# A transformer layer on one core: the trip of the weights' maxima moves into the even slot, and the FFN weights' preparation moves to other bodies

## The chip, the cores and the metric

The kernel runs on one core of a Trainium2 chip. Its engines are TensorE (PE in the profile, its weight loads PEld), VectorE (DVE), ScalarE (ACT), GpSimd (POOL) and SyncE (SP), which here only issues the DMAs. The metric is the device time of one execution in microseconds (us); a smaller one is better.

## The reference

One pre-norm layer in float32 on x of shape 4 x 1024 x 256: attention with 16 heads of 128, then a gated FFN of width 704 whose weights are rounded to -1, 0 and 1.

```python
def reference(x, w_qkv, w_out, w1, w2, w3):
    n = layernorm(x)
    q, k, v = split_heads(n @ w_qkv)                 # 16 heads of 128
    attn = softmax((q @ k.T) * 128 ** -0.5)          # 1024 x 1024 for each head and batch
    x = x + merge_heads(attn @ v) @ w_out
    n = layernorm(x)
    ...
    ternary = lambda w: clip(round(w / (mean(abs(w)) + 1e-8)), -1, 1)
    hidden = sigmoid(n @ ternary(w1).T) * (n @ ternary(w2).T)
    return x + hidden @ ternary(w3).T
```

## The kernel before

**Slots and bodies.** Attention goes over 4 batches x 16 heads x 2 chunks of 512 queries: 128 chunks. One chunk is one slot. Four slots (r = 0 to 3, which are two heads) make a body, and `bodies` runs 32 of them: the first and the last are written out apart (`first=True`, `last=True`), the others are hardware loops. r = 0 and 2 are the even slots, 1 and 3 the odd ones. Each slot has four steps, i = 0 to 3, one for each tile of 128 queries. All engines run the same slots and steps, each in its own fixed order, and semaphores tie them together.

**A step on each engine.** TensorE computes one score tile of the next chunk (`score_tile`, L468, 6 matmuls into one of two PSUM tiles `s_ps`) and one quarter of probabilities times v of this or the last chunk (`pv_part`, L484). In steps 0 and 1 it adds one unit of the next head's q or k (`kq_unit`, L446; q in even slots, k in odd ones), in step 2 a unit of v (`v_unit`, L458), in step 3 the output projection (`out_unit`, L496, two times 6 matmuls); in slot 2 the transposes of a LayerNorm tile follow (L601). VectorE takes the score tile's row maxima (`maximum`, L1043 and L1045). ScalarE then computes the exponential (L699) and its float16 high part (L708), GpSimd the low part (L402), and SP issues a transposing DMA for each part (`turn_high` L281, `turn_low` L285, `p_hl` to `pT`).

**VectorE's queue.** Besides the maxima it holds the low parts of q, k (`kq_low`, L1019), v (`v_low`, L1024) and the attention output (`o_low`, L1050), the row scales (L1056, L1058), the sums into `acc` (`add_out`, L1068, at step 0 for the slot before), a LayerNorm cut into small steps (`norm_step`), and the scaling of the weights. TensorE waits on several of these: `out_unit` in step 3 for `kq_low` of step 2 (semaphore `kq_lo`) and for `o_low`, `kq_unit` of step 0 for `add_out` (`acc_a`), the transposes of slot 2 for `v_low`.

**The weights of a head.** Every even slot begins on SP with the loads of a head's weights (`raw_load` L274, `raw_wo` L278). At step 3 of that slot VectorE reduces them to the largest magnitude in each partition (`w_maximum`: L921 for w_out, L923 for w_qkv). At the start of the odd slot SP writes these columns to DRAM (`values_out`, L290, `rows<-cst`), and after step 0's transposes it reads them back to all partitions (`values_in`, L293, `stage<-rows`, into `spread`). At step 1 of the odd slot VectorE waits for that and reduces across (`w_scale` with m = 0, `across`, L928); m = 1 and 2 follow in step 2 (L897, L902) and m = 3 in step 3 (L944). In the next even slot ScalarE and VectorE split the scaled weights into two float16 parts (`split_high` L717, `split_low` L1029).

**The FFN weights.** SP loads them at the end of the first body (`ffn_weights`). In the last body VectorE clears their padding (`pad`), ScalarE sums magnitudes in six passes (`magnitude`, L754), VectorE adds them (`magnitudes`), their sums take a trip through DRAM in slot 2, and VectorE waits for it at step 9 of 16 (`thresholds`) and writes the ternary weights at steps 10 to 15 (`ternary`). The FFN follows the attention.

## Time and profile before

| | us |
|---|---|
| median of three runs | 2387.25 (2381.11 to 2394.55) |
| the profiled execution, whole | 2386.4 |
| its span, first to last instruction | 2384.6 |
| TensorE matmuls busy | 2177.7 (91%) |
| VectorE busy | 1830.3 (77%) |
| ScalarE busy | 1591.5 (67%) |
| GpSimd busy | 1104.7 (46%) |

Busy time is what the engine's instructions take; waits on semaphores and the issue of DMAs are not in it. The matmuls are pipelined, so that one group of them begins before the modelled end of the group before. Start to start is therefore the better measure of TensorE's pace.

### The profile page before, as it was taken

The numbers are of one execution on the slowest core, as the hardware profiler recorded it, in microseconds if no ns is written. First come the engines' busy times: TensorE is split into PE (matmuls) and PEld (weight loads), VectorE is DVE, ScalarE is ACT, GpSimd is POOL, SyncE is SP. The second block draws the span as 40 slices with busy tenths as digits, with TensorE's granted clock in tenths as the row PEclk, the third lists the DMA queues.
The fourth block names the chain that finished last, engine by engine and source line by source line (L and its number), as shares of the span: only waits on it lengthen the run. The fifth ranks groups of instructions, "written<-read, shape, count | busy, mean of one in ns | idle before, by whom it ended". The sixth has DMA issues, their size and how long they took to land.

```text
span 2384.6 us, 46721 instructions
## 1 busy us (share of the span) xinstructions
PE 2177.7 (91%) x13120; PEld 1155.4 (48%) x13120; DVE 1830.3 (77%) x4045; ACT 1591.5 (67%) x2293; POOL 1104.7 (46%) x527
## 2 busy tenths in 40 slices
PE   3889999999999999999999999999999999999699
PEld 2445444444554455444554454445444544444355
DVE  5657777887778887877787778777877787778676
ACT  2656766767676767776677667766676776667444
POOL 2544444545454445545454444544554554454300
PEclk9999999999999999999999999999999999999899
DMA  4878767777777777777777777777776777677401
GB/s 113 148 155 147 139 134 137 148 143 142 139 148 146 137 141 152 147 141 136 151 145 139 136 148 145 142 138 148 140 142 133 154 146 143 130 149 138 87 28 44
DMA packets 1172040, 322.89 MB, mean 135 GB/s; under 512 B 1095264, under 2 KB 1171360, under 8 KB 1172000
## 3 DMA queue, kind: packets, MB, share of 16 engines
q1 hardware_dynamic: 1172000, 322.40, 69.6%
q8 instruction: 20, 0.33, 0.1%
q14 instruction: 20, 0.16, 0.0%
HBM read 49.55 MB, written 4.26 MB: 23 GB/s over the span
## 4 chain that ended last, share of the span: by engine, by line
issue 53%; POOL 33%; PE 6%; DVE 3%; DMA 2%; ACT 1%; SPq 1%; POOLq 1%; DVEq 0%; ACTq 0%
POOL p_hl L402 33%; PE s_ps L617 2%; DMA stage<-rows 1%; PE o_ps L661 1%; PE u_ps L661 1%; PE s_ps L468 1%; DVE mx L1043 1%; PE o_ps L484 1%; ACT prob L699 1%; POOLq L401 1%; SPq L285 0%; DMA acc<-x 0%; ACT p_hl L708 0%; DVE stage L1246 0%; SPq L281 0%
## 5 line engine op out<-in xcount | busy, mean ns | idle before, releaser
L402 POOL TENSOR_TENSOR p_hl<-prob,p_hl 128x1024 f16<-128x1024 f32 x512 | 1090.6, 2130 | 1121.1 <-ACT p_hl L708 1102.9
L699 ACT ACTIVATE prob<-s_ps,nbias,cst 128x1024 f32<-128x1024 f32 x512 | 616.2, 1204 | 641.1 <-DVE nbias L1045 637.4
L468 PE MATMUL s_ps<-kT,qT 128*128 128x512 f16 x3072 | 757.4, 383 | 4.1 <-ACT prob L699 3.9
L484 PE MATMUL o_ps<-pT,v 128*128 128x512 f16 x3072 | 747.4, 379 | 4.9 <-DMA pT<-p_hl 4.9
L1043 DVE TENSOR_REDUCE mx<-s_ps 128x1 f32<-128x1024 f32 x512 | 623.2, 1217 | 119.0 <-PE s_ps L468 115.5
L708 ACT CAST p_hl<-prob 128x1024 f16<-128x1024 f32 x512 | 535.1, 1045 | 44.9 <-ACT prob L699 1.5
L484 PEld LDWEIGHTS o_ps<-pT,v 128*128 128x128 f16 x3072 | 300.8, 98 | 369.8 <-issue 9.9
L468 PEld LDWEIGHTS s_ps<-kT,qT 128*128 128x128 f16 x3072 | 298.0, 99 | 318.2 <-issue 15.2
L446 PE MATMUL u_ps<-xnT,w_hl 128*128 (+1 forms) x1518 | 370.8, 380 | 14.4 <-DVE acc L1068 8.1
L928 DVE TENSOR_REDUCE cst<-stage 128x2 f32<-128x256 f32 (+1 forms) x66 | 28.6, 433 | 341.2 <-DMA stage<-rows 341.2
L446 PEld LDWEIGHTS u_ps<-xnT,w_hl 128*128 128x128 f16 x1518 | 143.7, 98 | 210.1 <-issue 19.9
L496 PE MATMUL u_ps<-wo_hl,o_hl 128*128 128x256 f16 x768 | 109.5, 280 | 140.9 <-DVE kT L1019 125.1
L458 PEld LDWEIGHTS u_ps<-w_hl,xnT 128*128 (+1 forms) x3048 | 180.9, 98 | 30.0
L458 PE MATMUL u_ps<-w_hl,xnT 128*128 128x128 f16 x3048 | 190.9, 219 | 0.0
L496 PEld LDWEIGHTS u_ps<-wo_hl,o_hl 128*128 128x128 f16 x768 | 71.4, 99 | 194.5 <-DVE kT L1019 153.9
L1045 DVE TENSOR_SCALAR nbias<-mx,cst 128x1 f32<-128x1 f32 x512 | 109.6, 214 | 18.1
L496 PE MATMUL o_ps<-wo_hl,o_hl 128*128 128x256 f16 x768 | 112.2, 285 | 0.0
L1068 DVE SCALAR_TENSOR_TENSOR acc<-u_ps,rlm,acc 128x256 f32 (+1 forms) x256 | 111.0, 474 | 1.5 <-PE u_ps L496 1.1
L1068 DVE SCALAR_TENSOR_TENSOR acc<-o_ps,rlm,acc 128x256 f32 (+1 forms) x256 | 111.7, 478 | 0.0
L1029 DVE SCALAR_TENSOR_TENSOR w_hl<-w_raw,cst,w_hl 128x768 f16<-128x768 f32 x61 | 98.2, 1610 | 0.0
L699 ACT ACTIVATION_READ_ACCUMULATOR prob<-s_ps,nbias,cst 128x1 f32 x512 | 98.1, 192 | 0.0
L1019 DVE SCALAR_TENSOR_TENSOR kT<-u_ps,kT 128x512 f16<-128x512 f32 x127 | 87.5, 689 | 11.8 <-ACT kT L686 6.3
(106 smaller groups left out, 1649.9 us busy)
## 6 DMA issues: line engine op xcount, KB each, us to landing
w_raw<-w_qkv SPq DMA_DIRECT2D x132, 192.0 KB, 2.8
pT<-p_hl SPq DMA_TRANSPOSE x1024, 3.3
wo_raw<-w_out SPq DMA_DIRECT2D x64, 128.0 KB, 2.7
stage<-rows SPq DMA_DIRECT2D x64, 128.0 KB, 3.4
out<-acc SPq DMA_DIRECT2D x8, 512.0 KB, 2.9
acc<-x SPq DMA_DIRECT2D x1, 2944.0 KB, 13.5
acc<-x SPq DMA_DIRECT2D x1, 1152.0 KB, 9.0
rows<-cst SPq DMA_DIRECT2D x64, 1.0 KB, 3.3
```

What stands on the lines that cost most here:

```text
L402: nc.gpsimd.tensor_tensor(p_hl[:, i, LO, :], prob[:, i, :], p_hl[:, i, HI, :], ALU.subtract).then_inc(p_lo, 1)
L446: last = nc.tensor.matmul(bank[:, :], w_hl[:, par, a, k, which * HD:(which + 1) * HD], xnT[:, b, k, bass.ds(x0 + c * CH, CH)], start=n == ...
L458: last = nc.tensor.matmul(bank[:, j * HD:(j + 1) * HD], xnT[:, b, k, bass.ds(x0 + c * CH + j * P, P)], w_hl[:, par, a, k, 2 * HD:3 * HD], ...
L468: last = nc.tensor.matmul(s_ps[i % 2][:, half * CH:(half + 1) * CH], qT[:, par, a, c * CH + i * P:c * CH + (i + 1) * P], kT[:, par, b, hal ...
L484: mm = nc.tensor.matmul(o_ps[c_par][:, :], v[:, par, a, t * P:(t + 1) * P], pT[:, c_par, b, t, :], start=m == 0, stop=m == len(PV) - 1)
L496: last = nc.tensor.matmul(bank[:, j * D:(j + 1) * D], o_hl[:, a, i * P:(i + 1) * P], wo_hl[:, par, b, :], start=n == 0, stop=n == 2)
L699: nc.scalar.activation(prob[:, i, :], s_ps[i % 2][:, :], ACT.Exp, bias=nbias[:, c:c + 1], scale=col(EXP_SC + head_par), accum_out=rsum[:, ...
L708: nc.scalar.copy(p_hl[:, i, HI, :], prob[:, i, :]).then_inc(p_hi, 1)
L1029: nc.vector.scalar_tensor_tensor(out=w_hl[:, par, LO, :, :], in0=w_raw[:, par, :, :], scalar=col(W_MUL + 2 * par), in1=w_hl[:, par, HI, :, :],
L1043: nc.vector.reduce_max(mx[:, c:c + 1], s_ps[i % 2][:, :], X).then_inc(s_max, 1)
L1045: nc.vector.tensor_scalar(nbias[:, c:c + 1], mx[:, c:c + 1], col(EXP_NSC + head_par), LN_P, ALU.mult, ALU.add).then_inc(s_bias, 1)
L1068: last = nc.vector.scalar_tensor_tensor(out=acc[:, z], in0=bank[:, j * D:(j + 1) * D], scalar=rlm[:, RW * c_mod + t:RW * c_mod + t + 1], i ...
```

## The change

The maxima (`w_maximum`) move from step 3 to step 2 of the even slot. Their write to DRAM moves on SP from the start of the odd slot to the even slot, behind step 2's low transpose, and the read back from behind step 0 of the odd slot to behind step 3 of the even one. VectorE's four scaling steps, spread over steps 1 to 3 of the odd slot, now all stand in step 3 of it; the second half of `out_scale` moves to step 0 of the even slot. The FFN weights are loaded at the end of the first slot of the first body, cleared and summed in that body; the sums' trip stands at the start of the last body, with a space of its own (`sum_spread`); `thresholds` stands at step 4 of the last body and `ternary` at steps 5, 7, 9, 11, 13 and 15. The splits stay where they were.

```diff
--- before.py
+++ after.py
@@ -115,6 +115,7 @@
         neg16 = stage[:, 2 * KD * F + FT * D:2 * KD * F + FT * D + FT * D // 2].bitcast(F16)
 
         spread = stage[:, 6144 - 4 * P:6144]
+        sum_spread = stage[:, 6144 - 8 * P:6144 - 5 * P]
 
         pf = prob[:, :, :].rearrange("p b c -> p (b c)")
         sig = pf[:, 0:2 * CH].rearrange("p (s n) -> p s n", s=2)
@@ -289,8 +290,10 @@
                 n = columns.stop - columns.start
                 sp.dma_start(place.rearrange("(p j) -> p j", j=n), cst[:, columns]).then_inc(landed, 16)
 
-            def values_in(place, n, landed):
-                sp.dma_start(spread[:, 0:P * n], place[None, :].broadcast_to([P, P * n])).then_inc(landed, 16)
+            def values_in(place, n, landed, onto=spread):
+                sp.dma_start(onto[:, 0:P * n], place[None, :].broadcast_to([P, P * n])).then_inc(landed, 16)
+
+            sums = rows_of(0, 3)
 
             raw_load(0, 0)
             raw_load(1, 1)
@@ -334,10 +337,11 @@
                         continue
 
                     z, turn = 1 - r // 2, it + 1 + r // 2
-                    if r % 2 == 1:
-                        sp.wait_ge(ident_set, 1)
-                        sp.wait_ge(w_max, n + 3)
-                        values_out(rows_of(z, 2), both(W_MAX, z), max_out[z])
+                    if last and r == 0:
+                        sp.wait_ge(max_in[0], 16 * BODIES)
+                        sp.wait_ge(g_sum, 1)
+                        values_out(sums, slice(G_SUM, G_SUM + 3), sum_out)
+                    maxima = r % 2 == 0 and not (last and r == 2)
                     for i in range(CT):
 
                         pvs, tiles = sp.compute_val(g), sp.compute_val(4 * g + 5 + i)
@@ -351,17 +355,18 @@
                             sp.wait_ge(pv_done, pvs)
                         sp.wait_ge(p_lo, tiles)
                         turn_low((r + 1) % 2, i)
-                        if i == 0 and r % 2 == 1:
+                        if i == 2 and maxima:
+                            sp.wait_ge(ident_set, 1)
+                            sp.wait_ge(w_max, n + 3)
+                            values_out(rows_of(z, 2), both(W_MAX, z), max_out[z])
+                        if i == 3 and maxima:
                             sp.wait_ge(ident_set, 1)
                             sp.wait_ge(max_out[z], 16 * turn)
                             values_in(rows_of(z, 2), 2, max_in[z])
-                        if i == 0 and last and r == 2:
-                            sp.wait_ge(g_sum, 1)
-                            values_out(rows_of(1, 3), slice(G_SUM, G_SUM + 3), sum_out)
-                        if i == 1 and last and r == 2:
+                        if i == 0 and last and r == 0:
                             sp.wait_ge(sum_out, 16)
-                            values_in(rows_of(1, 3), 3, sum_in)
-                    if first and r == BODY - 1:
+                            values_in(sums, 3, sum_in, sum_spread)
+                    if first and r == 0:
                         ffn_weights()
 
             bodies(sp, body)
@@ -787,8 +792,8 @@
                             if not first:
                                 act.wait_ge(out_b, 2 * n - 2)
                             split_wo_high(par)
-                        if last and 1 <= CT * r + i < 7:
-                            magnitude(CT * r + i - 1)
+                        if first and 0 <= CT * r + i - 8 < 6:
+                            magnitude(CT * r + i - 8)
                         if not (last and r == BODY - 1):
                             exponential((r + 1) % BODY, i, (r + 1) // 2 % 2, 4 * g + 4 + i)
                             p_high(i, 4 * g + 4 + i, 16 * g + 16)
@@ -923,9 +928,9 @@
                 return nc.vector.tensor_reduce(col(W_MAX + 2 * par), w_raw[:, par, :, :].rearrange("p k n -> p (k n)"), X,
                                                ALU.max, apply_absolute_value=True)
 
-            def across(z_out, columns, op):
-
-                return nc.vector.tensor_reduce(cst[:, z_out], spread[:, 0:P * columns].rearrange("q (p j) -> q j p", j=columns),
+            def across(z_out, columns, op, of=spread):
+
+                return nc.vector.tensor_reduce(cst[:, z_out], of[:, 0:P * columns].rearrange("q (p j) -> q j p", j=columns),
                                                X, op)
 
             def w_scale(par, landed, m, before):
@@ -982,7 +987,7 @@
 
             def thresholds():
                 dve.wait_ge(sum_in, 16)
-                step(across(slice(G_ALL, G_ALL + 3), 3, ALU.add))
+                step(across(slice(G_ALL, G_ALL + 3), 3, ALU.add, sum_spread))
                 step(nc.vector.tensor_scalar(cst[:, THR:THR + 3], cst[:, G_ALL:G_ALL + 3], 1.0 / (F * D), EPS_Q,
                                              ALU.mult, ALU.add))
                 step(nc.vector.tensor_scalar(cst[:, THR:THR + 3], cst[:, THR:THR + 3], 0.5, None, ALU.mult))
@@ -1155,10 +1160,13 @@
                             add_out(batch_of(it - 1) if r < 2 else batch_of(it), (r + 2) % BODY, 1, o_ps[r % 2], g - 2)
                         if i == 0 and r == TURN_R + 1:
                             turned_high()
-                        if r % 2 == 1 and i >= 2 and not (last and r == 3):
-                            w_scale(1 - par, None, 2 * i - 3, n + 1)
+                        scaling = r % 2 == 1 and i == 3 and not (last and r == 3)
+                        if scaling:
+                            w_scale(1 - par, 16 * (it + 1 + r // 2), 0, n + 1)
                         if m >= 0:
                             norm_step(m)
+                        if scaling:
+                            w_scale(1 - par, None, 1, n + 1)
                         if i in (1, 2) and has_kq(r, last):
                             dve.wait_ge(kq_hi, 2 * g + 6 + i)
                             bank = (bank_a, bank_b)[i - 1](r)
@@ -1169,6 +1177,8 @@
                         if i == 3 and has_v(r, last):
                             dve.wait_ge(v_hi, g + 3)
                             v_low(1 - par, r % 2, bank_a(r))
+                        if scaling:
+                            w_scale(1 - par, None, 2, n + 1)
                         if m >= 0:
                             norm_step(m + 1)
                         if i == 2 and not (first and r == 0):
@@ -1185,29 +1195,27 @@
                                 exponent_scales(par)
                             if i == 1:
                                 out_scale(1 - par, 0)
-                                w_scale(1 - par, 16 * (it + 1 + r // 2), 0, n + 1)
-                            if i == 2:
-                                w_scale(1 - par, None, 2, n + 1)
-                            if i == 3:
-                                out_scale(1 - par, 1)
+                        if r % 2 == 0 and i == 0 and not (first and r == 0):
+                            out_scale(par, 1)
                         if first and r == 0 and i == 1:
                             out_scale(0, 1)
                         if i == 3:
                             row_scales(r, g, par)
-                        if i == 3 and r % 2 == 0 and not (last and r == 2):
+                        if scaling:
+                            w_scale(1 - par, None, 3, n + 1)
+                        if i == 2 and r % 2 == 0 and not (last and r == 2):
                             w_maximum(1 - r // 2, 16 * (KD + (KD + 1) * (it + 1 + r // 2))).then_inc(w_max, 1)
                         if m >= 0:
                             norm_step(m + 2)
-                        if last:
-                            m = CT * r + i
-                            if m == 0:
-                                pad()
-                            elif m == 7:
-                                magnitudes()
-                            elif m == 9:
-                                thresholds()
-                            elif m >= 10:
-                                ternary((m - 10) // 2, m % 2)
+                        at = CT * r + i
+                        if first and at == 7:
+                            pad()
+                        if first and at == 15:
+                            magnitudes()
+                        if last and at == 4:
+                            thresholds()
+                        if last and at >= 5 and at % 2 == 1:
+                            ternary((at - 5) // 4, (at - 5) // 2 % 2)
 
             bodies(dve, body)
```

## Rows read from the trace of the kernel before

**Rows 1.** Waits, 132 to 2186 us: engine, tile, releaser: total, times, longest.

```profile
DVE cst L928 <- DMA stage<-rows: 298.2, 60, 9.6
...
PE u_ps L496 <- DVE kT L1019: 116.9, 60, 6.3
...
PE u_ps L601 <- DVE v L1024: 7.8, 8, 1.0
...
PE o_ps L484 <- DMA pT<-p_hl: 0.3, 1, 0.3
```

**Rows 2.** Timeline of VectorE, step 2 to the end of an odd slot.

```profile
1223.76 0.42 DVE L928 TENSOR_REDUCE cst<-stage 128x2 f32<-128x256 f32 x1 [4.56 <-DMA stage<-rows]
...
1226.95 1.22 DVE L1043 TENSOR_REDUCE mx<-s_ps 128x1 f32<-128x1024 f32 x1
...
1230.26 0.88 DVE L1068 SCALAR_TENSOR_TENSOR acc<-u_ps,rlm,acc 128x256 f32 x2
```

**Rows 3.** Windows: stretch, length, busy PE, PEld, DVE, ACT, POOL, PEclk, DMA share, GB/s.

```profile
132.15:2186.16 2054.01, 1919.96 (x11611) 1011.77 (x11610) 1614.19 (x3600) 1430.94 (x2041) 1022.61 (x481) 0.99 0.74 143
2186.16:2258.43 72.27, 53.55 (x286) 27.11 (x284) 49.91 (x105) 39.63 (x62) 29.60 (x14) 0.88 0.65 114
1261.30:1264.50 3.20, 3.20 (x15) 2.05 (x16) 3.13 (x14) 2.87 (x5) 2.13 (x1) 0.56 0.35 67
```

**Rows 4.** Timeline of TensorE's matmuls: start, duration, line, tile, count, idle before.

```profile
93.43 1.44 PE L496 MATMUL u_ps<-wo_hl,o_hl 128*128 128x256 f16 x6 [4.57 <-DVE kT L1019]
...
1211.32 1.46 PE L468 MATMUL s_ps<-kT,qT 128*128 128x512 f16 x6
...
1223.02 1.46 PE L468 MATMUL s_ps<-kT,qT 128*128 128x512 f16 x6
1224.31 1.46 PE L484 MATMUL o_ps<-pT,v 128*128 128x512 f16 x6
1227.07 0.81 PE L496 MATMUL u_ps<-wo_hl,o_hl 128*128 128x256 f16 x6 [1.30 <-DVE kT L1019]
...
1228.38 1.46 PE L468 MATMUL s_ps<-kT,qT 128*128 128x512 f16 x6
...
1261.30 1.10 PE L496 MATMUL u_ps<-wo_hl,o_hl 128*128 128x256 f16 x6 [2.50 <-DVE kT L1019]
```

**Rows 5.** Timeline of SP's issues, an even slot and the start of the odd.

```profile
1202.88 0.42 SPq L278 DMA_DIRECT2D wo_raw<-w_out  x1
...
1211.12 1.23 SPq L285 DMA_TRANSPOSE pT<-p_hl  x1
...
1214.70 1.23 SPq L285 DMA_TRANSPOSE pT<-p_hl  x1
...
1220.53 0.48 SPq L293 DMA_DIRECT2D stage<-rows  x1
```

**Rows 6.** The page's DMA issues: count, KB each, median us from issue to landing.

```profile
wo_raw<-w_out SPq DMA_DIRECT2D x64, 128.0 KB, 2.7
...
rows<-cst SPq DMA_DIRECT2D x64, 1.0 KB, 3.3
```

**Rows 7.** Timeline of VectorE, step 3 of the even slot 2.

```profile
1208.47 1.22 DVE L1043 TENSOR_REDUCE mx<-s_ps 128x1 f32<-128x1024 f32 x1
...
1209.87 0.68 DVE L1024 SCALAR_TENSOR_TENSOR v<-u_ps,v 128x512 f16<-128x512 f32 x1
...
1210.97 0.40 DVE L921 TENSOR_REDUCE cst<-wo_raw 128x1 f32<-128x256 f32 x1
1211.30 0.94 DVE L923 TENSOR_REDUCE cst<-w_raw 128x1 f32<-128x768 f32 x1
```

**Rows 8.** The line of `split_low`: least, median and longest ns, first and last start.

```profile
L1029 DVE SCALAR_TENSOR_TENSOR w_hl<-w_raw,cst,w_hl x61: 1006/1766/1890, 104.5 to 2158.5; 128x768 f16<-128x768 f32 x61
```

**Rows 9.** Groups of instructions by line: count, busy us, mean ns, idle before.

```profile
L402 POOL TENSOR_TENSOR p_hl<-prob,p_hl 128x1024 f16<-128x1024 f32 x512 | 1090.6, 2130 | 1121.1 <-ACT p_hl L708 1102.9 <-PE o_ps L458 18.2
...
L601 PE MATMUL u_ps<-ident,xn 128*128 128x128 f32 x94 | 16.2, 280 | 7.8 <-DVE v L1024 7.8
```

## The prediction

> **What bounds the kernel now.** I read five views in this order. The waits of the 30 inner bodies say who is idle: VectorE stands 298.2 us for the read back of the maxima, 60 times, and TensorE 116.9 us, also 60 times, for the low part of k, which VectorE writes after that wait [rows 1]. So one trip stalls two engines, once in each odd slot. VectorE's timeline shows the place: it idles 4.56 us for the trip, and only then come the tile maximum, `kq_low` and `o_low` of step 2, so that `out_unit` in step 3 is late [rows 2]. SP's timeline shows why: the read back is issued at 1220.53, while the maxima had been reduced at 1211.30 + 0.94 = 1212.24 [rows 5, 7].
>
> TensorE's timeline gives its pace without waits [rows 4]. The odd slot begins at 1211.32 and its step 3 at 1223.02: 11.70 us. A group of 6 matmuls takes 1224.31 - 1223.02 = 1.29, and `out_unit` 1228.38 - 1227.07 = 1.31. A slot without a wait is 11.70 + 2 x 1.29 + 1.31 = 15.59 us. Here `out_unit` could have begun at 1223.02 + 2.58 = 1225.60 and began at 1227.07: 1.47 lost, where the row says 1.30, since groups overlap.
>
> The windows give the whole: the 30 inner bodies take 2054.01 us [rows 3], 68.47 each. Four clean slots are 62.36, and the slot 2 transposes add about 0.5 (16.2 us over 32 bodies [rows 9]): 62.9. So 5.6 us a body are above the pace. The waits of [rows 1] are (116.9 + 7.8) / 30 = 4.2 of it. The rest is what follows a long wait: after one of 2.50 us [rows 4] the next 3.20 us ran at a granted clock of 0.56 [rows 3], near the lower of the two levels (1.2 of 2.4 GHz), with TensorE idle before the fall. So ending the waits should also give back slow matmuls.
>
> **The change, part by part.** *The trip moves earlier.* In the rows of an even slot, SP's write stands behind the low transpose issued at 1211.12, so it goes out at about 1212.4. The maxima, reduced ahead of the step 3 maximum of 1208.47 [rows 7], are then some 3 us old. The write lands 3.3 us later [rows 6], at 1215.7. The read back stands behind the low transpose of 1214.70, which ends at 1215.93, so SP hardly waits, and issues at about 1216. Before, it took 1223.76 - 1220.53 = 3.2 us to VectorE [rows 2, 5]; so it is there at 1219.3. Its reader now stands behind the maximum of step 3 in the odd slot, at the earliest 1223.02 + 1.46 + 1.2 = 1225.7. Over 6 us are left, and the wait of 298.2 goes. Queued on SP behind the two small DMAs are step 3's high transpose and the next slot's first; each is put back by about 0.5 us of issue (0.48 for the read back [rows 5]). TensorE waited once, 0.3 us, for a transpose in these bodies [rows 1], and each is used a slot later, so this costs nothing while they have 0.5 us to spare.
>
> *Odd slots.* VectorE now has all four scaling steps in step 3. From its step 3 maximum to `add_out` it took 1230.26 - 1226.95 = 3.31 us, with two small steps of the old order in it [rows 2]; the reduction across adds 0.42, the other steps take the place of those that leave. In a clean slot the maximum begins 1.46 after the step; `add_out` ends at 1.46 + 3.31 + 0.42 + 0.88 = 6.07. TensorE's next `kq_unit`, which waits for it, is due at 2.58 + 1.31 + 2.58 = 6.47. That is 0.4 to spare: nothing lost, but the cover is thin. Each us beyond it costs TensorE a us, 60 times.
>
> *Even slots.* `w_maximum` goes ahead of step 3's maximum: 1211.30 - 1210.97 + 0.94 = 1.27 us [rows 7]. In slot 2 VectorE came to that maximum with no marked wait [rows 7], so it may be late by all of it. The transposes of slot 2 wait for `v_low`, which ends 1.40 + 0.68 after the maximum's start [rows 7], in a clean slot at 1.46 + 2.08 = 3.54, and are due at 3.89. The spare 0.35 leaves a loss of 0 (if VectorE, no longer behind, has idle time there) to 0.92 us. I take 0.4 in slot 2 and none in slot 0, which has no such transposes and no LayerNorm apply.
>
> So a body becomes 62.9 + 0.4 = 63.3, and 30 bodies give 30 x (68.47 - 63.3) = 155 us. The bounds: at 62.9, 167; with 2.5 us of new waits a body, 92.
>
> *The FFN weights.* The last body up to the FFN takes 72.27 us with TensorE 53.55 and VectorE 49.91 busy [rows 3]. Its two trips, of the maxima and of the sums, now start a slot or more before their readers. Gain between 0 and 72.27 - 53.55 = 18.7. `thresholds` and `ternary` are VectorE work that stays, and the last chunk's transposes follow its exponentials, so I take 57 us for the stretch, 7 above VectorE: a gain of 15. In the first body the stall of 4.57 us [rows 4] and its like in slot 3 go, but the FFN loads now stand ahead of slot 1's transposes and `pad` makes VectorE wait for them. Between 0 and 8 us gained, I take 4. The six magnitude passes hide in ScalarE's idle time, 63.3 - 1430.94 / 30 = 15.6 us a body [rows 3]; without that cover they cost a few us, once.
>
> **The sum**, against the profiled execution: span 2384.6 - 155 - 15 - 4 = 2210.6, and 1.8 around it (2386.4 - 2384.6): 2212. The runs' median lies 0.9 above that execution, so 2213.
>
> **The rivals.** *Crowding on VectorE.* The trip ends in time, but the even slot's VectorE work gets in TensorE's way. `split_low` takes 1.01 us at least and 1.89 at most [rows 8], so something holds it, and its likely partner is GpSimd's pass of 2.13 us [rows 9]. If that grows to a whole pass, VectorE is 2.13 - 0.88 = 1.25 later, and with the 1.27 of `w_maximum` the transposes wait 2.5 - 0.35 = 2.2 us a body, 1.8 above my 0.4: 30 x 1.8 = 54, 2267. For it: no marked idle ahead of [rows 7]. Against it: VectorE is busy 1614.19 / 30 = 53.8 of 63.3 us, so it catches up within the body. The Trainium skill states such a rule ("SBUF — State Buffer", Who interferes with whom): a Vector instruction with two SBUF inputs is shut out for the whole of a GpSimd instruction that reads SBUF, while a `tensor_reduce` never is. By that rule the split can be held for a whole pass, but `w_maximum` cannot, and the time would be up to this rival's 2267; the trace agrees so far as [rows 8] go, 0.88 of 2.13.
>
> *The trip still ends late.* If the write is behind its time by the 6 us left, VectorE waits in step 3 in place of step 1 and TensorE keeps its 5.6 us a body; only the last body's gain is left: 2387 - 15 = 2372. Against it: the landing times of [rows 6] would have to double and more.
>
> *The wait moves to the weights (slower).* `w_maximum` now wants the head's weights a step earlier. In slot 2 their last load is issued at 1202.88 [rows 5] and lands 2.7 later [rows 6], at 1205.6; the reduction would come before the maximum of 1208.47 [rows 7], at 1208.4: 2.8 us to spare, and I take 1.5 for slot 0. Past that VectorE stands ahead of step 3's maximum, and past about 1.5 more TensorE does. It decides when a load lands 2.7 + 1.5 + 1.5 = 5.7 us after its issue, and it makes the kernel slower once TensorE's new wait passes 5.6 / 2 = 2.8 us an even slot, at 8.5 us. At 9.5 us the price is 3.8 a slot, 60 x 3.8 = 228: 2213 + 228 = 2441, and a gain is gone. Against it: the median of 2.7.
>
> **How the numbers follow.** Near pace 0.70; crowding 0.18; trip still late 0.05; weights late 0.04; parts of these, 0.03. The likeliest is 2213, its own range 2193 (12 less with bodies at 62.9, 4 less in the last body, 4 in the first) to 2240 (0.9 us more a body, half of crowding's excess over the pace). The range reaches into crowding: 2190 to 2278, which leaves out the two late cases and the far end of crowding. Half a per cent, 12 us, is about what can be told from no change. Faster by more: 0.70 + 0.18 and most of the parts and of the late trip, 0.92; within: 0.04; slower: 0.04.
>
> **What would show it.** In the profile after: VectorE's wait for the read back gone from the list but for the first trips; TensorE's wait for k's low part gone with it; bodies at 63 to 64 us; a granted clock at 1.00 in the inner bodies; a wait of TensorE's transposes for `v_low`, some 10 us in total, is the step I am least sure of. The prediction is wrong if VectorE shows a wait on the weights' loads in step 2, if `kq_unit` waits for `add_out` by over 0.5 us a slot, or if the first body gets longer.

## The result and the profile after

The changed kernel takes 2209.28 us (median of four runs, 2208.50 to 2209.85); the kernel before, run beside it, took 2390.33. The ratio is 0.9247 (0.9218 to 0.9277): 7.5% faster, 4 us under the 2213 predicted. The profiled execution has a span of 2206.9 us, against 2384.6 before.

First the windows of the changed kernel: the first body, the 30 inner bodies, the last body, and the FFN with the end (stretch, length, busy PE, PEld, DVE, ACT, POOL, PEclk, DMA share, GB/s).

```profile
52.82:127.07 74.25, 62.48 (x362) 31.60 (x363) 48.32 (x105) 53.64 (x82) 42.57 (x21) 0.95 0.92 172
127.07:2017.12 1890.05, 1885.13 (x11612) 1013.86 (x11610) 1602.54 (x3602) 1435.25 (x2041) 1022.56 (x480) 1.00 0.80 154
2017.12:2080.72 63.60, 51.85 (x286) 26.19 (x284) 55.23 (x108) 34.10 (x49) 28.28 (x13) 0.95 0.70 127
2080.72:2206.90 126.18, 119.73 (x739) 71.82 (x737) 86.66 (x157) 59.43 (x102) 0.00 (x0) 1.00 0.10 34
```

Beside [rows 3]: the inner bodies went from 2054.01 to 1890.05, so 164.0 of the 177.7 us come from them, 63.00 us each instead of 68.47. TensorE is busy in 1885.13 of 1890.05. The same matmuls were busy 1919.96 before, so 34.8 of the 164 us are busy time. By estimate two things make it up. The trace of before has the granted clock at the lower of its two levels for 34 us of these bodies, the changed kernel's trace not at all (its mean is 1.00): half of that, 17 us, is lost. And a group of matmuls ahead of a wait counts as busy to its modelled end, 0.17 us beyond the pace (1.46 against 1.29 [rows 4]): at the 100 waits of TensorE in these bodies another 17, which is waiting too. The last body went from 72.27 to 63.60, a gain of 8.7. The first went from 79.59 (52.56 to 132.15 in the trace of before) to 74.25 and began 0.26 later. The FFN took 126.17 before and is unchanged.

The waits of the changed kernel in the inner bodies (engine, tile, releaser: total, times, longest):

```profile
DVE mx L1048 <- PE s_ps L473: 235.4, 263, 1.8
...
PE u_ps L606 <- DVE v L1029: 4.9, 15, 0.3
```

In these bodies no engine waits for a DMA any more, and the two waits that made [rows 1] (298.2 on VectorE, 116.9 on TensorE) are gone. VectorE's main wait is now for TensorE's scores. TensorE's one wait is the transposes' for `v_low`, 4.9 us.

SP's issues in the same slots of the changed kernel (start, duration, what); the odd slot begins at 1214.86:

```profile
1214.75 1.23 SPq L286 DMA_TRANSPOSE pT<-p_hl  x1
1216.08 0.53 SPq L291 DMA_DIRECT2D rows<-cst  x1
...
1220.05 0.48 SPq L294 DMA_DIRECT2D stage<-rows  x1
```

VectorE at step 3 of that odd slot, in the changed kernel:

```profile
1228.05 1.22 DVE L1048 TENSOR_REDUCE mx<-s_ps 128x1 f32<-128x1024 f32 x1
...
1229.44 0.41 DVE L933 TENSOR_REDUCE cst<-stage 128x2 f32<-128x256 f32 x1
...
1231.87 0.88 DVE L1073 SCALAR_TENSOR_TENSOR acc<-u_ps,rlm,acc 128x256 f32 x2
```

And TensorE in the same step and the next:

```profile
1226.56 1.46 PE L473 MATMUL s_ps<-kT,qT 128*128 128x512 f16 x6
1227.85 1.46 PE L489 MATMUL o_ps<-pT,v 128*128 128x512 f16 x6
1229.15 0.82 PE L501 MATMUL u_ps<-wo_hl,o_hl 128*128 128x256 f16 x6
...
1230.46 1.46 PE L473 MATMUL s_ps<-kT,qT 128*128 128x512 f16 x6
...
1233.05 1.24 PE L451 MATMUL u_ps<-xnT,w_hl 128*128 x5
```

The read back is issued 5.2 us into the odd slot, where it was 9.2 (1220.53 - 1211.32, [rows 4, 5]). Such a read takes 3.6 us to land, by the median of the page, so it is there at about 1223.7, 5.8 us ahead of the reduction at 1229.44. `add_out` ends at 1232.75, 0.3 before TensorE's `kq_unit` at 1233.05, which shows no wait. The slot takes 1230.46 - 1214.86 = 15.60 us.

### The profile page after: what moved, and what is told of

Same layout as the page of the kernel before. It is cut to its first block, busy times and chain, and to the rows that moved or that the text cites. A ratio compares the mean times of both kernels' runs of the same rounds, so it can differ in the third digit from the quotient of the medians.

```text
span 2206.9 us, 46722 instructions
## 1 busy us (share of the span) xinstructions
PE 2139.3 (97%) x13120; PEld 1155.8 (52%) x13120; DVE 1821.7 (83%) x4045; ACT 1595.9 (72%) x2293; POOL 1105.4 (50%) x527
## 4 chain that ended last, share of the span: by engine, by line
PE 80%; DVE 13%; issue 4%; DMA 1%; SPq 1%; POOL 1%; ACT 0%; DVEq 0%; ACTq 0%; POOLq 0%
PE s_ps L473 25%; PE o_ps L489 25%; PE u_ps L451 13%; PE u_ps L463 7%; DVE mx L1048 5%; PE u_ps L501 3%; PE o_ps L501 3%; PE s_ps L622 3%; DVE acc L1073 1%; PE o_ps L666 1%; PE u_ps L666 1%; DVE cst L928 1%; DVE v L1029 1%; DVE qT L1024 1%; PE u_ps L606 1%
## 5 line engine op out<-in xcount | busy, mean ns | idle before, releaser
L473 PE MATMUL s_ps<-kT,qT 128*128 128x512 f16 x3072 | 748.7, 380 | 9.0 <-ACT prob L704 8.9
L501 PE MATMUL u_ps<-wo_hl,o_hl 128*128 128x256 f16 x768 | 104.8, 273 | 2.1 <-issue 2.1
L501 PE MATMUL o_ps<-wo_hl,o_hl 128*128 128x256 f16 x768 | 104.8, 273 | 0.0
L1055 DVE SCALAR_TENSOR_TENSOR o_hl<-o_ps,o_hl 128x512 f16<-128x512 f32 x128 | 87.0, 680 | 3.9 <-ACT o_hl L719 3.9
```

The lines of the kernel that those rows point to most:

```text
L473: last = nc.tensor.matmul(s_ps[i % 2][:, half * CH:(half + 1) * CH], qT[:, par, a, c * CH + i * P:c * CH + (i + 1) * P], kT[:, par, b, hal ...
L501: last = nc.tensor.matmul(bank[:, j * D:(j + 1) * D], o_hl[:, a, i * P:(i + 1) * P], wo_hl[:, par, b, :], start=n == 0, stop=n == 2)
```

## The experiments

Two things were open: which of the two moves, of the trip or of its reader, ended the stall; and why the last body gained 8.7 us where 15 were predicted. Each kernel is the changed one with parts put back or altered. The kernel before was run beside each set and took 2410.0 us beside the first four, 2388.7 beside the next four, 2393.4 and 2417.9 beside the last two sets. Ratios are to the run beside it; between the new kernels I compare stretches of their profiles. Each stretch is of one execution: first bodies with the same program range from 74.25 to 75.75 us, so differences of 1.5 us between first bodies mean little; last bodies with the late signs and the early trip agree within 0.4.

| us | first body | inner bodies, each | last body | median |
|---|---|---|---|---|
| before | 79.59 | 68.47 | 72.27 | 2390.3 |
| changed | 74.25 | 63.00 | 63.60 | 2209.3 |
| both moves for the maxima, FFN weights as before | 71.99 | 63.14 | 68.63 | 2212.5 |
| FFN weights alone | 84.61 | 68.58 | 65.74 | 2404.5 |
| late trip, late reader | 77.57 | 62.73 | 64.26 | 2205.0 |
| early trip, early reader | 75.61 | 63.46 | 67.23 | 2225.4 |
| signs late | 74.40 | 63.00 | 57.92 | 2203.7 |
| signs a body earlier | 74.86 | 63.01, then 70.03 | 62.22 | 2214.6 |
| single columns | 75.04 | 63.00 | 61.13 | 2205.7 |
| combined, signs a body earlier | 75.75 | 62.73, then 72.61 | 62.65 | 2209.9 |
| combined, signs late | 74.86 | 62.73 | 61.76 | 2199.3 |
| combined, both ends early | 74.97 | 62.73 | 58.08 | 2196.5 |
| the same with single columns | 75.10 | 62.73 | 57.65 | 2195.9 |

### The two moves for the maxima alone

The trip and its reader stay where the change put them; the FFN weights' part goes back:

```diff
-                    if first and r == 0:
+                    if first and r == BODY - 1:
                         ffn_weights()
...
-                        if first and 0 <= CT * r + i - 8 < 6:
-                            magnitude(CT * r + i - 8)
+                        if last and 1 <= CT * r + i < 7:
+                            magnitude(CT * r + i - 1)
```

Padding, sums, their trip, thresholds and signs are put back in the same way.

> The maxima's trip, their reduction and the scaling steps as in the changed kernel; the FFN weights' load, magnitudes, sums and signs as before. Theory (the inner bodies' 164 of the 178 us gained come from the trip alone, and the last body's small gain of 8.7 us is the sums' wait): inner bodies at 63.0 us each as in the changed kernel, a wait of VectorE of 5 to 10 us for the sums in the last body again, total 2212 to 2225 us. Rival (the FFN weights' part takes some of the inner bodies' gain): inner bodies over 63.5 us, total over 2230 us.

It took 2212.50 us, ratio 0.9167 (0.9144 to 0.9191). VectorE's wait for the sums in its last body:

```profile
DVE cst L932 <- DMA stage<-rows: 9.2, 1, 9.2
```

For the inner bodies the theory holds: the two moves for the maxima alone make them 63.14 us. Of the last body's 8.7 us it holds in part: the body is 5.0 us longer than in the changed kernel, with a wait of 9.2 for the sums in it, but 3.6 of the 8.7 (72.27 - 68.63) are still there, so they came with the maxima. The first body, which has no magnitudes and the FFN loads only at its end, is 2.3 us shorter.

### The FFN weights alone

```diff
-                    maxima = r % 2 == 0 and not (last and r == 2)
+                    if r % 2 == 1:
+                        sp.wait_ge(ident_set, 1)
+                        sp.wait_ge(w_max, n + 3)
+                        values_out(rows_of(z, 2), both(W_MAX, z), max_out[z])
                     for i in range(CT):
...
-                        if i == 2 and maxima:
-                            sp.wait_ge(ident_set, 1)
-                            sp.wait_ge(w_max, n + 3)
-                            values_out(rows_of(z, 2), both(W_MAX, z), max_out[z])
```

The read back, `w_maximum` and the scaling steps are put back to their old places too.

> The FFN weights' part as in the changed kernel; the maxima's trip, their reduction and the scaling steps as before. Theory: VectorE waits some 5 us a slot for the read-back as before, inner bodies 68 to 69 us; only the last body gains, total 2372 to 2388 us, 2 to 18 us under the kernel before. Rival: the FFN weights' part is worth nothing or costs, 2389 us or more.

It took 2404.45 us against 2410.02 beside it, ratio 0.9970 (0.9955 to 0.9985): 5.6 us faster, inside the theory's 2 to 18. By the absolute numbers, which were laid on a run of before at 2390, it would have been the rival's, 2389 or more. The windows of this kernel's first, inner and last bodies, from the fastest of its eleven executions (2388.92 us), show a gain that is partly given back:

```profile
53.05:137.66 84.61, 63.86 (x362) 32.47 (x363) 48.53 (x106) 52.40 (x81) 40.51 (x21) 0.90 0.78 150
137.66:2195.20 2057.54, 1923.21 (x11613) 1014.30 (x11610) 1609.40 (x3606) 1432.56 (x2042) 1024.50 (x481) 0.99 0.74 142
2195.20:2260.94 65.74, 52.95 (x286) 27.23 (x285) 51.73 (x103) 34.00 (x49) 29.13 (x14) 0.92 0.66 125
```

Its first body's wait for the maxima:

```profile
DVE cst L932 <- DMA stage<-rows: 21.8, 2, 15.0
```

The last body gains 6.5 us, and the first body loses 5.0. The trip of the maxima is now right behind the FFN loads on SP: its read back is issued at 92.62, where it was 85.62 in the kernel before, and VectorE waits 15.0 us for it, where it waited 8.7. The inner bodies are 3.5 us longer in this profile than in that of before, so that the 5.6 us between the medians can't be laid to single stretches. With the late reader, the late trip behind the early FFN loads costs less: 77.57 us for the first body (next section) against 74.25 with the early trip.

### The reader's move alone, and the trip's alone

The first kernel puts the trip back and leaves the reader where the change put it:

```diff
-                    maxima = r % 2 == 0 and not (last and r == 2)
+                    if r % 2 == 1:
+                        sp.wait_ge(ident_set, 1)
+                        sp.wait_ge(w_max, n + 3)
+                        values_out(rows_of(z, 2), both(W_MAX, z), max_out[z])
...
-                        if i == 2 and maxima:
-                            sp.wait_ge(ident_set, 1)
-                            sp.wait_ge(w_max, n + 3)
-                            values_out(rows_of(z, 2), both(W_MAX, z), max_out[z])
-                        if i == 3 and maxima:
+                        if i == 0 and r % 2 == 1:
                             sp.wait_ge(ident_set, 1)
                             sp.wait_ge(max_out[z], 16 * turn)
                             values_in(rows_of(z, 2), 2, max_in[z])
...
-                        if i == 2 and r % 2 == 0 and not (last and r == 2):
+                        if i == 3 and r % 2 == 0 and not (last and r == 2):
                             w_maximum(1 - r // 2, 16 * (KD + (KD + 1) * (it + 1 + r // 2))).then_inc(w_max, 1)
```

> The changed kernel with the trip to DRAM put back where it was (write at the head of the odd slot, read-back behind its first pair of transposes, reduction in the fourth step of the even slot); only the reader, the scaling steps, stands where the change put it, in the last step of the odd slot. In the kernel before the read-back landed some 2 us ahead of the place where the reader now stands. Theory (the reader's place alone removes the wait): no wait on the read-back over 0.5 us a slot, inner bodies 63 to 63.5 us, total 2203 to 2225 us. Rival (the early trip is needed): bodies shorter by 5 us bring the reader forward more than the trip, a wait of over 1 us a slot stays, inner bodies over 64.5 us, total over 2255 us.

The second keeps the early trip and puts the reader and the scaling steps back to steps 1 to 3:

```diff
-                        if scaling:
-                            w_scale(1 - par, 16 * (it + 1 + r // 2), 0, n + 1)
...
                                 out_scale(1 - par, 0)
+                                w_scale(1 - par, 16 * (it + 1 + r // 2), 0, n + 1)
```

> The changed kernel with the reader put back (across in the second step of the odd slot, the following three scaling steps behind it as before); the reduction and the trip stay early. Theory (the early trip alone nearly suffices): the read-back lands within 0.6 us of the reader, inner bodies 63 to 64.2 us, total 2205 to 2245 us. Rival (both moves are needed): a VectorE wait of 1 us or more a slot stays, inner bodies over 65 us, total over 2270 us.

They took 2204.95 (ratio 0.9138, 0.9115 to 0.9161) and 2225.40 us (0.9222, 0.9199 to 0.9245). The windows of the kernel with only the reader moved, first, inner and last bodies:

```profile
53.31:130.88 77.57, 64.04 (x362) 32.27 (x363) 48.71 (x105) 53.74 (x82) 42.61 (x21) 0.91 0.83 163
130.88:2012.72 1881.84, 1881.84 (x11613) 1014.53 (x11611) 1595.04 (x3602) 1434.26 (x2041) 1021.99 (x480) 1.00 0.81 155
2012.72:2076.98 64.26, 52.89 (x286) 26.43 (x284) 54.96 (x108) 34.07 (x49) 28.25 (x13) 0.92 0.70 127
```

Its read back on SP, in an odd slot that begins at 1213.19, and below it VectorE's reader:

```profile
1222.69 0.48 SPq L294 DMA_DIRECT2D stage<-rows  x1
```

```profile
1227.77 0.41 DVE L932 TENSOR_REDUCE cst<-stage 128x2 f32<-128x256 f32 x1
```

By its modelled ends TensorE has no idle time at all in the 1881.84 us of the inner bodies, 62.73 each. The old trip is read back to VectorE by about 1226.4 (3.7 us, this page's median), and the reader that moved from step 1 to step 3 asks at 1227.77. So the reader's move alone ends the stall, and the early trip in the inner bodies was not needed. It even costs a little there: without it, and with `w_maximum` back in step 3, the transposes no longer wait for `v_low`, and a body is 0.27 us shorter than in the changed kernel (8.2 us over 30; 4.9 of it is the wait listed above). Which of the two, SP's order or `w_maximum`'s step, gives the 8.2 was not separated.

The waits of the kernel with the early trip and the old reader, inner bodies:

```profile
DVE cst L933 <- DMA stage<-rows: 69.7, 60, 2.6
...
PE u_ps L606 <- DVE v L1029: 9.1, 16, 1.6
```

The early trip alone leaves VectorE a wait of 69.7 / 60 = 1.2 us a slot, more than the 0.6 that its theory gave and as much as the rival's. But the bodies are only 0.46 us longer than in the changed kernel, as the theory had it: a wait of 1.2 us on VectorE is nearly covered, where one of 5 was not.

### The last body: signs late, or a body earlier

The first kernel puts thresholds and signs back to the steps that they had before; the sums still come early:

```diff
-                        if last and at == 4:
+                        if last and at == 9:
                             thresholds()
-                        if last and at >= 5 and at % 2 == 1:
-                            ternary((at - 5) // 4, (at - 5) // 2 % 2)
+                        if last and at >= 10:
+                            ternary((at - 10) // 2, at % 2)
```

> The changed kernel with the thresholds and signs of the FFN weights put back to the tenth to sixteenth step of the last body; their sums still arrive in the first slot of it. Theory (the last body gained 8.7 us in place of 15 because the signs, spread between the maxima of the scores, hold the exponentials up): last body 57 to 61 us in place of 63.6, no wait of TensorE on the exponentials over 2 us there, total 2203 to 2207 us. Rival (VectorE has the same passes to do, and GpSimd's passes hold them wherever they stand): last body 62 to 66 us, total 2207.5 to 2212 us.

The second writes the body ahead of the last out by itself and gives it the sums' trip, the thresholds and two of the three weights:

```diff
+            body(BODIES - 2, norms=(False, True))
...
+                        if before_last and at in (5, 7, 9, 11):
+                            ternary((at - 5) // 4, (at - 5) // 2 % 2)
+                        if last and at in (5, 7):
+                            ternary(2, (at - 5) // 2)
```

> The changed kernel with the body ahead of the last written out by itself; the sums' trip, the thresholds and the signs of the first two FFN weights stand in it, only the third's signs in the last body. Theory (VectorE, 55.2 of 63.6 us busy, sets the last body's length): some 6 us of VectorE's work leave it, last body 56 to 61 us, the body ahead of it 63 to 65 us, total 2201 to 2206.5 us. Rival (the last body is set by the chain of exponentials and transposes at its end): last body 62.5 us or more, total 2208 to 2213 us.

Late signs took 2203.68 us (ratio 0.9224, 0.9202 to 0.9247), signs a body earlier 2214.59 (0.9268, 0.9246 to 0.9290). The last body with late signs:

```profile
2017.20:2075.12 57.92, 50.43 (x286) 25.91 (x284) 50.84 (x106) 34.19 (x49) 27.65 (x13) 0.97 0.76 139
```

The last two bodies with signs a body earlier:

```profile
1954.84:2024.87 70.03, 64.83 (x388) 34.00 (x386) 61.34 (x125) 47.87 (x69) 34.48 (x16) 0.98 0.81 142
2024.87:2087.09 62.22, 52.78 (x286) 26.58 (x284) 51.27 (x97) 34.36 (x49) 27.90 (x13) 0.92 0.72 126
```

So it is not the amount of VectorE's work: with two of the three weights' signs gone VectorE is 4.0 us less busy, but the last body only 1.4 us shorter than in the changed kernel, and the body that got them 7.0 longer. That kernel fits neither its theory nor its rival: its last body lies between them, and its time above both. It is the place of the work: with the same work late, the stretch is 57.92, near the 57 predicted, and VectorE is busy 4.4 us less. What the early place does shows in VectorE's timeline of the last body of the changed kernel:

```profile
2046.20 2.11 DVE L902 TENSOR_SCALAR cst<-cst 128x2 int32<-128x2 int32 x1
...
2049.21 1.91 DVE L1063 TENSOR_SCALAR rlm<-rl,cst 128x5 f32<-128x5 f32 x1
...
2057.45 1.75 DVE L884 TENSOR_SCALAR xn<-acc,mv,ln_y 128x256 f32<-128x256 f32 x1
...
2059.98 2.81 DVE L1009 TENSOR_SCALAR w2q<-stage,cst 128x1408 f16<-128x1408 f32 x1
```

and in GpSimd's, the same stretch of the same kernel:

```profile
2046.15 2.13 POOL L407 TENSOR_TENSOR p_hl<-prob,p_hl 128x1024 f16<-128x1024 f32 x1 [1.89 <-ACT p_hl L713]
2048.97 2.13 POOL L407 TENSOR_TENSOR p_hl<-prob,p_hl 128x1024 f16<-128x1024 f32 x1 [0.68 <-ACT p_hl L713]
2056.93 2.13 POOL L407 TENSOR_TENSOR p_hl<-prob,p_hl 128x1024 f16<-128x1024 f32 x1 [5.83 <-ACT p_hl L713]
2059.71 2.34 POOL L407 TENSOR_TENSOR p_hl<-prob,p_hl 128x1024 f16<-128x1024 f32 x1 [0.66 <-ACT p_hl L713]
```

Each of these passes begins just after one of GpSimd's. The first three end with it, within 0.2 us (2048.31 and 2048.28, 2051.12 and 2051.10, 2059.20 and 2059.06); the fourth took 1.87 us more than the 0.94 of the same pass over the first weight. The first is 159 ns at its shortest in this trace, the second 229. The third is as long in the kernel with late signs (1.75), so the signs' place is not its cause; the other three take 0.28, 0.23 and 0.94 there. The first two stand ahead of a score tile's maximum, and the exponential behind that comes late:

```profile
2054.36 1.21 ACT L704 ACTIVATE prob<-s_ps,nbias,cst 128x1024 f32<-128x1024 f32 x1 [5.53 <-DVE nbias L1050]
```

TensorE waits for it, and its next two groups take 4.28 us (2055.71 to 2059.99) at a granted clock of 0.60, where two groups take 2.59 at pace:

```profile
2055.71 2.01 PE L473 MATMUL s_ps<-kT,qT 128*128 128x512 f16 x6 [4.62 <-ACT prob L704]
2057.51 2.64 PE L489 MATMUL o_ps<-pT,v 128*128 128x512 f16 x6
2059.99 1.46 PE L473 MATMUL s_ps<-kT,qT 128*128 128x512 f16 x6
```

So this one place costs 4.6 + 1.7 = 6.3 us. TensorE's waits in this body of the changed kernel:

```profile
PE o_ps L489 <- DMA pT<-p_hl: 5.0, 1, 5.0
PE s_ps L473 <- ACT prob L704: 4.6, 1, 4.6
PE u_ps L501 <- issue: 2.1, 1, 2.1
```

and with late signs:

```profile
PE o_ps L489 <- DMA pT<-p_hl: 6.0, 3, 4.6
PE u_ps L501 <- issue: 1.5, 1, 1.5
```

Only the wait for the exponential is gone, as the theory of late signs had it; the wait for the last transposes stays.

### Single columns

To see whether GpSimd's passes really hold VectorE's, the two scaling steps that handle two columns are done one column at a time, in the same places:

```diff
+                elif m in (1, 2):
+                    for k in range(2):
+                        z = [slice(q + 2 * par + k, q + 2 * par + k + 1) for q in (W_ALL, W_EXP, W_INV)]
+                        ins = power_of_two(z[0], z[1]) if m == 1 else inverse_scale(z[1], z[2])
+                    ins.then_inc(w_step, 1)
```

> The changed kernel with the two scaling steps that handle two columns at once (the exponent's bits, then the inverse) done as two instructions of one column each. Theory (VectorE's element-wise passes over several columns wait for the running pass of GpSimd, those over one column don't, as the one-column lines of the changed kernel's trace keep 0.20 to 0.21 us): the longest of these instructions is under 0.3 us in place of 2.1, the last body 61 to 63 us, total 2206 to 2208.5 us. Rival (any of VectorE's passes can be held): an instruction of one column of 1 us or more is in the trace, total 2208 to 2212 us.

It took 2205.68 us (ratio 0.9230, 0.9207 to 0.9252), 3.6 under the changed kernel. The line of the exponent's bits in the changed kernel (least, median and longest ns, first and last start, forms):

```profile
L902 DVE TENSOR_SCALAR cst<-cst x65: 159/399/2108, 15.2 to 2046.2; 128x2 int32<-128x2 int32 x64, 128x4 int32<-128x4 int32 x1
```

and in the kernel with single columns:

```profile
L902 DVE TENSOR_SCALAR cst<-cst x129: 143/145/169, 15.1 to 2046.8; 128x1 int32<-128x1 int32 x128, 128x4 int32<-128x4 int32 x1
```

The theory holds for these steps. That the single columns just miss GpSimd's passes can be ruled out by start times: of the 64 passes over two columns 62 began while a GpSimd pass ran, and each of them ended 0.02 to 0.03 us after it (the other two took 0.16 and 0.17 us); of the 128 over one column 124 began so, and none took more than 0.16. The last body is 2.5 us shorter, of the 5.7 that late signs give. How the rest divides between the other held passes and the signs' own passes ahead of the maxima was not separated. The inner bodies stay at 63.00.

### Put together

Three versions take the late trip and late reader for the inner bodies. The first also has the early trip in the first body, and the signs a body earlier:

```diff
+                    if r % 2 == 1 and not first:
...
+                        values_out(rows_of(z, 2), both(W_MAX, z), max_out[z])
...
-                        if i == 2 and maxima:
+                        if first and r % 2 == 0 and i == 2:
...
```

> A version put together from the runs: in the first body the maxima's trip as in the changed kernel, in all others as in the kernel before (in the odd slot), the reader in the last step of the odd slot throughout; the sums' trip, the thresholds and two of the three weights' signs in the body ahead of the last, written out by itself. Theory (the parts add up): first body 74 to 75 us, inner bodies 62.7 us, last body 56 to 61 us, total 2194 to 2201 us. Rival (the last body doesn't shorten, or the bodies' gains don't add): 2202 us or more.

It took 2209.86 us (ratio 0.9250, 0.9231 to 0.9269), the rival's 2202 or more: the inner bodies came as expected, but the body with the signs took 72.61 us and the last one 62.65. The second has the signs late instead:

> The parts that were best by themselves, together: in the first body the maxima's trip as in the changed kernel, in all others in the odd slot as in the kernel before; the reader in the last step of the odd slot throughout; the FFN weights' sums as in the changed kernel, the thresholds and signs in the tenth to sixteenth step of the last body. Theory (the parts add up): first body 74.3 to 75.8 us, inner bodies 62.7 us, last body 57.5 to 59 us, the tail as ever 126.2 us; total 2194 to 2200 us. Rival (the gains of the inner bodies and of the last one have the same source and don't add): 2202 us or more.

It took 2199.28 us (ratio 0.9189, 0.9174 to 0.9203), inside the theory's range, but its last body is 61.76 us, not 57.5 to 59. By VectorE's timeline of that body the late trip is at fault, with a wait of 2.64 us for the read back and a scaling step of 1.72 us behind it:

```profile
2039.86 0.42 DVE L936 TENSOR_REDUCE cst<-stage 128x2 f32<-128x256 f32 x1 [2.64 <-DMA stage<-rows]
...
2040.32 1.72 DVE L905 TENSOR_SCALAR cst<-cst 128x2 int32<-128x2 int32 x1
```

So the third has the early trip in the last body too:

```diff
+                    early = (first or last) and r % 2 == 0 and not (last and r == 2)
+                    odd = r % 2 == 1 and not (first or last)
```

> The combined version with the late signs, and the maxima's trip of the last body early too, as in the changed kernel; only the 30 inner bodies have the trip in the odd slot. Theory (the combined version's last body, 61.8 us against 57.9 with the early trip, lost 2.6 us to a wait for the read-back and 1.4 us to a scaling step held up behind it): last body 57.5 to 59 us, no wait for the read-back in it, total 2194 to 2197 us. Rival (the order of the last body is a matter of chance alignment with GpSimd's passes): last body 60 us or more, total 2197.5 us or more.

A fourth adds the single columns to it, by the edit above:

> The same with the two scaling steps done one column at a time. Theory (with the signs late the two-column steps of the last body are not held, 0.28 us at most): no gain, total within 2 us of the version before it. Rival (they are held at other places too): 2 us or more faster.

They took 2196.49 us (ratio 0.9085, 0.9052 to 0.9117) and 2195.85 (0.9080, 0.9047 to 0.9112), 13 us or 0.6% under the changed kernel's 2209.28. That one was timed in another set of runs, but the ranges of the runs are far apart: 2195.97 to 2198.63 and 2195.20 to 2197.26 against 2208.50 to 2209.85. The windows of the third, first, inner and last bodies:

```profile
53.55:128.52 74.97, 63.39 (x362) 31.98 (x363) 48.31 (x105) 53.65 (x82) 42.59 (x21) 0.91 0.91 170
128.52:2010.36 1881.84, 1881.84 (x11613) 1014.65 (x11610) 1595.68 (x3602) 1434.32 (x2041) 1022.06 (x480) 1.00 0.82 155
2010.36:2068.44 58.08, 50.61 (x287) 25.92 (x285) 50.92 (x106) 34.19 (x49) 27.66 (x13) 0.97 0.78 140
```

The last body is as expected and has no wait for the read back, so the late trip was at fault. Single columns add nothing beyond the spread, as the theory said.

## Why the prediction came out where it did

- **What bounded the kernel.** Right. The two waits of [rows 1] went, and with them the slow matmuls behind them: some 17 of the 34.8 us by which TensorE is less busy, by the estimate above.
- **The inner bodies.** Predicted 63.3 and 155 us, measured 63.00 and 164.0. Most of the excess of 9.0 is in the loss taken for slot 2: 0.4 us a body, 12 in all ("some 10 us in total"), where the trace shows 4.9 us in 15 waits.
- **The trip.** Predicted landing 8.0 us into the odd slot with over 6 us to spare, measured about 8.8 and 5.8. The working missed that the spare was not needed: by [rows 2] the old read back was there at 1223.76, and the clean slot's new reader was put at 1225.7 at the earliest. These two numbers stood in one paragraph, and say that the reader's move is enough. The experiment showed it.
- **`add_out` in the odd slot.** Predicted 0.4 us to spare, measured 0.3, no wait.
- **The first body.** Predicted a gain of 4, measured 5.1 (79.59 - 74.25 - 0.26). The wait of `pad` that it names is there, 3.5 us. First bodies of the same program differ by up to 1.5 us, so the nearness to 4 says little.
- **The last body.** This step failed: "I take 57 us for the stretch, 7 above VectorE: a gain of 15". Measured were 63.60 and 8.7. The wait for the sums went as predicted (leaving it in costs 5.0 us more). What was mis-sized is the signs' new place, costed at nothing: spread between the maxima of the scores, the signs' passes and the passes that GpSimd's then hold delay an exponential, which costs 6.3 us in one place. With the signs in their old steps the stretch is 57.92. Holds of a whole GpSimd pass were weighed in the prediction, for `split_low` in the inner bodies alone; the term of the last body had none.
- **The rivals.** VectorE's crowding did not come in the inner bodies, where VectorE waits 235.4 us for TensorE's scores and so catches up. Nor did `split_low`'s hold grow to a whole pass: its longest is 1885 ns, as before, and its median fell from the 1766 of [rows 8] to 1402. No load was late there, and the trip had time. In the last body the crowding did come, where nothing was put down for it.

The errors partly cancel: 9.0 us more from the inner bodies, 6.3 less from the last, 1.1 more from the first make 3.8; by unrounded terms 3.7, the distance from 2210.6 to the span of 2206.9. That the total came so near is luck to that extent.

## What to carry to other kernels

When a change moves both ends of a transfer, compare the old landing time with the new reader's place, and the new landing time with the old reader's: one move may be enough, and the other may cost something of its own. A wait that is gone is not all gain where the work behind it moves too: look at what each moved pass stands in front of, and which engine's passes it then meets. Stretches written out apart (a first and a last body) deserve their own working, and often their own order.

## What the runs showed of the hardware

A VectorE pass over two columns took 2.11 us, 13 times its shortest 0.159, when GpSimd had started its pass 0.05 us ahead; it ended with GpSimd's pass, as did all 62 that began inside one. Done as two passes of one column, none took over 0.16 us in 128, of which 124 began inside a pass of GpSimd. The Trainium skill states a rule ("SBUF — State Buffer", Who interferes with whom): VectorE's second pair of memory ports is GpSimd's, a `tensor_scalar` can enter a mode that takes it, whoever issues first has it for the whole instruction, and a `tensor_reduce` never takes part. The rows agree: the four long passes above are all `tensor_scalar`, and of the reductions of w_qkv's maxima 17 ran beside a GpSimd pass in the changed kernel and took at most 0.94 us, as the others did (0.95).

The kernel before took 2388.7 to 2417.9 us beside the four sets, while no version without the stall spread by more than 6 us over its own runs. The longest of these executions, 2432.09 us, has a mean granted clock of 0.975, the shortest, 2381.56, one of 0.986. Whether the chip or the slow matmuls after waits make the difference was not tried.
